# A routed expert layer beside windowed attention, first stage: normalisation moved one more group ahead of the logits, routing one slot back

### What does this kernel compute?

```python
xn = _layernorm(x)                                  # eps 1e-5
out = x + attn(xn) + ffn(xn)
# attn: t = xn; t + (windowed attention of rmsnorm(t) * g) @ Wo
# ffn:
logits = xt @ wg                                    # 8192 x 128
gates = softmax(logits); e1 = argmax(gates); e2 = argmax(without e1)
loc1, loc2 = running counts of each expert's rows   # places, 128 at most
buf[e * 128 + loc] = xt                             # gather by expert
yb = einsum("ecd,edf->ecf", buf, we)                # 128 products 128x512x512
y = g1 * yb[idx1] + g2 * yb[idx2]
```

### Which lines change?

Row statistics and factors are now made two groups ahead of the group whose logits are formed, and the normalised rows one group ahead. In slot g ACT alternates the copies of group g's transposed rows with the normalisation of group g+1, keeps group g's logits, takes the root for group g+2, and then makes identity masks and sums of group g-1. DVE ranks group g-1 first, then takes the spread of g+2, places g-1 and makes the factors of g+2. PE runs the transposes and logits of g, with the table of g-2 and the positions of g-1 between them. The normalised rows lie in two buffers (`rows` and the new `xa_odd`), one for even and one for odd groups, with a semaphore for each buffer's stores. ACT's wait on POOL's second form before it overwrites the factors is gone. Two groups of statistics are made ahead of the loops, and the last ranking comes behind them. The semaphores' declarations and the waits for all stores, which now go over both buffers, are left out here.

```diff
-        rowsT, xa1, xp1 = xT1, rows, ysb
+        rowsT, xa1, xp1 = xT1, (rows, xa_odd), ysb
         y1, y2 = rows[:, 0:2, :], rows[:, 2:4, :]
...
                         wait(sp, xa_made, n + 1)
-                        sp.dma_start(xa_rows[bass.ds(n * P, P), :], xa1[:, j, :]).then_inc(xa_out[j], 16)
+                        sp.dma_start(xa_rows[bass.ds(n * P, P), :], xa1[h][:, j, :]).then_inc(xa_out[h][j], 16)
                         wait(sp, xpx_made, n + 1)
...
                         norm_tiles(i, h + 1)
-                    count_group(i, h)
+                    if not (is_first(i) and h == 0):
+                        count_group(*group_back(i, h))
             repeated(pool, NG, norm_body)
+            count_group(NG - 1, 1)
             for j in range(TB):
-                pool.wait_ge(xa_out[j], 16 * NB)
+                for h in range(2):
+                    pool.wait_ge(xa_out[h][j], 16 * NG)
             pool.wait_ge(idx_made, 1)
...
-            def transposes(g, j):
+            def transposes(g, h, j):
                 n = g * TB + j
...
                 for k in range(KT):
-                    ins = nc.tensor.transpose(t_ps[j % 2][:, k * P:(k + 1) * P], strided(xa1[:, j, :], k), ident[:, :])
+                    ins = nc.tensor.transpose(t_ps[j % 2][:, k * P:(k + 1) * P], strided(xa1[h][:, j, :], k), ident[:, :])
                 ins.then_inc(t_done, 1)
...
-            def front(i, h, between=lambda j: None):
-                i, h = group_in_body(i, h)
+            def front(i, h, between):
                 g = i * 2 + h
-                transposes(g, 0)
+                transposes(g, h, 0)
                 for j in range(1, TB):
-                    transposes(g, j)
+                    transposes(g, h, j)
                     logits(g, h, j - 1)
...
-            front(0, 0)
-
             def norm_body(i):
                 for h in range(2):
-                    last, first = is_last(i, NG) and h == 1, is_first(i) and h == 0
                     def between(j):
-                        if j == 1 and not first:
-                            table(*group_back(i, h))
-                        if j == 2:
-                            positions(i, h)
-
-                    if last:
-                        between(1)
-                        between(2)
-                    else:
-                        front(i, h + 1, between)
+                        if j == 1 and not is_first(i):
+                            table(i - 1, h)
+                        if j == 2 and not (is_first(i) and h == 0):
+                            positions(*group_back(i, h))
+
+                    front(i, h, between)
             repeated(pe, NG, norm_body)
+            table(NG - 1, 0)
+            positions(NG - 1, 1)
             pe.wait_ge(before_step, NB * 3)
...
-            def norms(g, h, j):
-
-                n = g * TB + j
-
-                wait(act, xa_out[j], g * 16)
-                wait(act, t_done, n + 1 - TB)
-                sc.activation(xa1[:, j, :], x1[:, h, j, :], ACT.Identity, bias=nbias[:, j:j + 1], scale=inv[:, 1, j:j + 1]).then_inc(xa_made, 1)
+            def norms(i, h, j):
+
+                i, h = group_in_body(i, h)
+                g = i * 2 + h
+                if j == 0:
+                    wait(act, factors_made, g * 3 + 1)
+
+                wait(act, xa_out[h][j], i * 16)
+                wait(act, t_done, (g - 2) * TB + j + 1)
+                sc.activation(xa1[h][:, j, :], x1[:, h, j, :], ACT.Identity, bias=nbias[:, j:j + 1], scale=inv[:, 1, j:j + 1]).then_inc(xa_made, 1)
...
                 wait(act, log_made, g + 1)
-
-                wait(act, xpx_made, g * TB)
                 sc.activation(inv[:, :, :], log_ve[:, :, :], ACT.Exp, scale=-0.5).then_inc(root_made, 1)
             def front(i, h):
-                i, h = group_in_body(i, h)
                 g = i * 2 + h
-                wait(act, factors_made, g * 3 + 1)
-                norms(g, h, 0)
-                norms(g, h, 1)
                 for j in range(TB):
...
                     sc.activation(xT1[:, j % 2, :, :], t_ps[j % 2][:, :], ACT.Copy).then_inc(xT_made, 1)
-                    if j + 2 < TB:
-                        norms(g, h, j + 2)
+                    if not (is_last(i, NG) and h == 1):
+                        norms(i, h + 1, j)
                 keep_logits(g, h)
...
             root_of(0)
-            front(0, 0)
+            for j in range(TB):
+                norms(0, 0, j)
+            root_of(1)
...
                 for h in range(2):
-                    if not (is_last(i, NG) and h == 1):
-                        root_of(i * 2 + h + 1)
-                        front(i, h + 1)
-                    put_ids(i, h)
-                    sums(i, h)
+                    front(i, h)
+                    if not is_last(i, NG):
+                        root_of(i * 2 + h + 2)
+                    if not (is_first(i) and h == 0):
+                        put_ids(*group_back(i, h))
+                        sums(*group_back(i, h))
             repeated(act, NG, norm_body)
+            put_ids(NG - 1, 1)
+            sums(NG - 1, 1)
             act.wait_ge(gate_made, 1)
...
             ve_.tensor_scalar(gvec_q[:, :], gvec[:, :], SCALE, None, ALU.mult).then_inc(gvec_scaled, 1)
-            first = Chain(dve, stat_step, 0)
-            spread(0, 0, first)
-            factors(0, first)
+            for g in range(2):
+                chain = Chain(dve, stat_step, g * STATS)
+                spread(0, g, chain)
+                factors(g, chain)
...
                     g = i * 2 + h
-                    chain = Chain(dve, stat_step, (g + 1) * STATS)
-                    if not (is_last(i, NG) and h == 1):
-                        spread(i, h + 1, chain)
+                    if not (is_first(i) and h == 0):
+                        rank(*group_back(i, h))
+                    if not is_last(i, NG):
+                        chain = Chain(dve, stat_step, (g + 2) * STATS)
+                        spread(i + 1, h, chain)
                     if not (is_first(i) and h == 0):
                         place(*group_back(i, h))
-                    if not (is_last(i, NG) and h == 1):
-                        factors(g + 1, chain)
-                    rank(i, h)
+                    if not is_last(i, NG):
+                        factors(g + 2, chain)
             repeated(dve, NG, norm_body)
+            rank(NG - 1, 1)
             place(NG - 1, 1)
```

More of the change, by code:

```diff
@@ L158, in telephone_moe @@
         x1 = early_sb("x1", [P, 2, TB, D])
+        xa_odd = early_sb("xa_odd", [P, TB, D])
         bn6 = early_sb("bn6", [P, TB, 6])
@@ L224, in telephone_moe @@
         factors_made, xa_made, xpx_made = sem("factors_made"), sem("xa_made"), sem("xpx_made")
-        xa_out, xpx_out = sems("xa_out", TB), sems("xpx_out", TB)
+        xa_out, xpx_out = [sems(f"xa_out{h}_", TB) for h in range(2)], sems("xpx_out", TB)
         t_done, xT_made = sem("t_done"), sem("xT_made")
@@ L279, in routed @@
             for j in range(TB):
-                eng.wait_ge(xa_out[j], 16 * NB)
+                for h in range(2):
+                    eng.wait_ge(xa_out[h][j], 16 * NG)
                 eng.wait_ge(xpx_out[j], 16 * NB)
```

### Where does the old version spend its time?

One profiled execution on the slowest core, in us unless ns is written; L12 is line 12 of the kernel. 1 busy time (PEld: TensorE's weight loads), 2 busy tenths in 40 slices (PEclk: granted clock), 3 DMA queues, 4 the chain that ended last, 5 costly groups with the idle time before them and its releaser, 6 DMA issues.

```text
span 2045.4 us, 45975 instructions
## 1 busy us (share of the span) xinstructions
PE 1900.5 (93%) x14613; PEld 1376.1 (67%) x14628; DVE 1229.5 (60%) x2452; ACT 956.8 (47%) x3135; POOL 1080.2 (53%) x1242
## 2 busy tenths in 40 slices
PE   5666669999999999999999999999999999999997
PEld 4555545555455556777787787787887777777874
DVE  5566643322311112777787777777777777777774
ACT  4555532311111111555655555555555555555553
POOL 3333332222222220666766766766766766766765
PEclk8777779999999999999999999999999999999997
DMA  8475539999999996222212112212212212212220
GB/s 301 167 256 205 185 107 395 408 401 406 382 407 405 399 401 234 62 64 80 66 62 87 57 62 87 64 54 87 67 56 82 67 56 82 67 58 80 67 61 28
DMA packets 113131, 340.59 MB, mean 167 GB/s; under 512 B 14016, under 2 KB 14016, under 8 KB 96576
## 3 DMA queue, kind: packets, MB, share of 16 engines
q1 hardware_dynamic: 74176, 239.37, 31.0%
q0 software_dynamic: 20480, 67.13, 10.3%
q10 hardware_dynamic: 18432, 33.56, 4.3%
HBM read 256.12 MB, written 83.89 MB: 166 GB/s over the span
## 4 chain that ended last, share of the span: by engine, by line
PE 42%; issue 26%; POOL 25%; ACT 3%; DVE 2%; POOLq 1%; DMA 0%; ACTq 0%; SPq 0%; DVEq 0%
PE score_ps L685 21%; POOL probs L477 13%; PE bank L706 6%; POOL rows L503 5%; PE score_ps L604 4%; POOL v_change L488 3%; PE score_ps L676 3%; PE score_ps L595 2%; POOL pT_prev L482 2%; ACT junk_z L895 1%; PE bank L786 1%; PE score_ps L754 1%; PE bank L776 1%; PE bank L639 1%; POOLq L39 1%
## 5 line engine op out<-in xcount | busy, mean ns | idle before, releaser
L992 ACT ACTIVATE probs<-merged,nmx 128x128 f32<-128x128 f32 x1024 | 399.1, 391 | 169.6 <-DVE nmx L1260 166.1
L685 PE MATMUL score_ps<-wexp,xT 128*128 128x512 f32 x1024 | 461.6, 594 | 1.5 <-DVE xT L1160 1.5
L482 POOL TENSOR_TENSOR pT_prev<-pT_all,keep_prev 128x512 f32<-128x512 f32 x256 | 299.2, 1169 | 274.5 <-ACT pT_all L971 274.4
L477 POOL TENSOR_TENSOR probs<-probs,rsum 128x512 f32<-128x512 f32 x256 | 315.4, 1232 | 40.7 <-DVE rsum L1269 40.7
L1160 DVE COPY xT<-score_ps 128x512 f32<-128x512 f32 x128 | 88.5, 692 | 382.1 <-PE score_ps L676 381.9
L685 PEld LDWEIGHTS score_ps<-wexp,xT 128*128 128x128 f32 x1024 | 186.6, 192 | 186.4 <-issue 186.4
L706 PE MATMUL bank<-xT_hi,wqkv_hi 128*128 128x256 f32 x1024 | 299.9, 293 | 2.5 <-DVE xT_lo L1229 2.2
L971 ACT ACTIVATE pT_all<-bank 128x512 f32<-128x512 f32 x256 | 153.4, 599 | 302.2 <-PE bank L786 301.6
L706 PE MATMUL bank<-xT_hi,wqkv_lo 128*128 128x256 f32 x1024 | 289.1, 282 | 0.0
L706 PE MATMUL bank<-xT_lo,wqkv_hi 128*128 128x256 f32 x1024 | 288.6, 282 | 0.0
L919 ACT ACTIVATE ysb<-score_ps 128x512 f32<-128x512 f32 x128 | 76.4, 597 | 416.6 <-PE score_ps L685 416.6
(11 more groups left out here) (157 smaller groups left out, 3269.9 us busy)
## 6 DMA issues: line engine op xcount, KB each, us to landing
wexp<-in_L_ffn_we SPq DMA_DIRECT2D x128, 1024.0 KB, 8.0
yb_rows<-ysb ACTq DMA_DIRECT2D x128, 256.0 KB, 7.7
x<-in_L_attn_x SPq DMA_DIRECT2D x64, 256.0 KB, 4.1
xa_rows<-rows SPq DMA_DIRECT2D x64, 256.0 KB, 3.9
xpx_rows<-ysb SPq DMA_DIRECT2D x64, 256.0 KB, 4.0
xa<-xa_rows SPq DMA_DIRECT2D x32, 512.0 KB, 5.0
acc<-xpx_rows SPq DMA_DIRECT2D x64, 256.0 KB, 4.8
out<-acc SPq DMA_DIRECT2D x64, 256.0 KB, 2.2
```

Of the source, the lines that this page charges most:

```text
L477: gp.tensor_tensor(part, part, rsum[:, s % 2, :].unsqueeze(2).to_broadcast([P, 4, P]), ALU.mult).then_inc(probs_scaled, 1)
L482: gp.tensor_tensor(pT_prev[:, s % 2, :], pT_all[:, s % 2, :], keep_prev[:, :], ALU.mult).then_inc(pT_made, 1)
L685: ins = mm(y_ps[b % 2][:, :], rowsT[:, b % 2, k, :], wexp[:, b, k, :], start=(k == 0), stop=(k == KT - 1))
L992: ins = sc.activation(probs[:, s % 2, hh * P:(hh + 1) * P], merged[:, s % 2, hh * P:(hh + 1) * P], ACT.Exp, bias=nmx[:, s % 2, hh:hh + 1], ...
```

### What were the times without the change?

| quantity | before |
|---|---|
| median of 3 runs | 2047.76 us (2044.69 to 2051.71) |
| the profiled execution | 2047.92 us, span 2045.4 us |
| PE busy | 1900.5 us (93%) |
| DVE busy | 1229.5 us (60%) |
| ACT busy | 956.8 us (47%) |
| POOL busy | 1080.2 us (53%) |

### Did it help?

Faster: a run takes 1.7% less time than it did.

The changed kernel takes 2014.27 us in the median (2013.78 to 2015.19, 4 runs), beside 2046.76 us of the kernel before; the ratio is 0.983, with 0.9804 to 0.9856 as its interval. The forecast was 1998 us. The profiled execution has a span of 2012.5 us, 32.9 less than before.

The account below looks back on a forecast made before the run. The prediction took a ring through ACT and PE to bound the first stage, with no engine full. Its terms: 2048 - 47 (shorter slots) + 3 (first slot) - 6 (better clock) = 1998 us, range 1983 to 2014.

Parts of the forecast that it names:

- a ring through ACT and PE: First stage: dependent work on ACT and PE sets the 17.0 us between kept logits; the change makes it 13.9 us.
- The length of the first stretch: First stage, end of a keep to first logits: root 0.5, masks and sums 3.4, copy 0.7; 4.6 us instead of 7.8.
- The rest of the slot: First stage, first logits to the end of the next keep: taken as 9.3 us, giving a slot of 13.9 us.
- The 6 us set down for a better clock: First stage, PE: idle about 4 us instead of 6.6, faster products, up to 1 us a slot, 6 us in all.
- The start: First slot: about 3 us lost, as four tiles are normalised and a second spread is awaited before its first copy.
- DVE's ring: First stage, DVE: factors to the end of placing 12.0 us, 12.6 with the root, just under the slot.
- The ring through the stores: First stage: table, positions and ACT's longer work ring through the store queue, half a microsecond over today's slot; 2056 us, slower 0.03.
- The gain is kept whole: Expert stage: full of DMA and starting only when routing is done, so the first stage's whole gain reaches the end.

### Why was the prediction right in its direction and 16 us too low?

The kernel went from 2046.8 to 2014.3 us; forecast was 1998. **The main cause of the gain is that factors, row normalisation and the first transposes left the ring from one group's kept logits to the next.** The slot, the time between two groups' kept logits, fell from 17.1 to 14.6 us in the mean of the last 14, 35.4 us in all. From the end of a keep to the next group's first logits it took 7.8 us before and 4.6 after. With the deeper pipeline but the root taken in its old place the kernel took 2019.0 us, and with the earlier root alone, without the pipeline, 2035.2.

- **What binds.** The forecast said that no engine is full and that a ring through ACT and PE sets the slot. Right: making the stretch 3.2 us shorter shortened the slots, and DVE still had 2.3 us of idle time before its factors where the root came 3.4 us later.
- **The length of the first stretch.** The forecast left root, masks and sums, and one copy between a keep and the first logits, 4.6 us; measured 4.6.
- **The rest of the slot, from the first logits to the end of the next keep, taken as 9.3 us and unchanged: this is the term that was mis-sized.** It is 9.5 us in one slot of three and 10.1 and 11.1 in the two others, 10.1 in the mean. The slot became 14.6 us and not 13.9, 0.6 us a slot short of the forecast gain, some 8 us over 14 slots. The cause is the granted clock. Before the change PE came out of its 6.6 us of idle time into transposes and first logits at the lower level (granted clock 0.50), and was in part back at the higher one for the table (0.67; 1.50 us for its eight products in the slot read, 0.35 us each over the loop). Now the transposes stand ahead of the idle time, and what comes out of it at the lower level is first logits, table (granted clock 0.51; 1.95 us, 0.41 each over the loop), the next transposes (1.09 instead of 0.71) and in some slots the second logits (1.91 instead of 1.06), all in this stretch. Products of zeros in the 4.2 us of idle time held the clock up: 12.6 us a slot, 1987.5 us in all. So the clock costs 2.0 us a slot after the change. Before it, with the 6.6 us filled in the same way, slots of the first stage went from 17.1 to 15.4 us: 1.8. With PE filled in both kernels the rest of the slot is 8.05 us before and 7.9 after, so nothing but the clock made it longer. The clock's whole bill grew by less, 0.25 us a slot, since some 0.4 of the 3.2 us taken off the first stretch had been transposes at the lower clock: the shorter path alone is worth 2.8 us a slot, and not 3.1.
- **The 6 us set down for a better clock.** They didn't come. The step of the forecast that failed is that less idle time (4.2 instead of 6.6 us) would by itself bring the clock back sooner. The granted clock still fell in a gap of 4.2 us: the first logits behind it took 1.7 to 2.1 us in the last 14 slots, 1.8 to 2.1 before the change, and 1.16 where the gap was filled.
- **The start.** Forecast was a loss of 3 us up to the first keep, and it was 2.4. But the first interval between keeps, put down as a gain of 3.1 us, became 1.8 us longer (13.6 instead of 11.8), 4.9 us off. The third group's rows are wanted a slot earlier, and DVE waited 1.2 to 1.6 us for each of its four tiles. With the first weights loaded behind these rows the rows came 1.6 us earlier and the interval fell to 10.7 us; the other half of that gain is again the clock, 1.00 instead of 0.50 from 32 to 38 us. But a later interval grew from 14.6 to 17.3 and the kernel took 2017.4 us: the loss was moved and not taken away.
- **DVE's ring.** The forecast held that DVE has a ring of 12.6 us that needs the early root to stay under the slot. With the root put back it should have been 16.0 us, and slots were 14.7. It was a chain of 11.8 us whose end is wanted only a slot later, so it must fit into a slot and closes on nothing. This cost the forecast nothing.
- **The ring through the stores**, named as the strongest way to end slower. It didn't form: from 45 to 245 us ACT waits in the trace for PE alone, and the stores of normalised rows land 3.0 and 2.1 us after their issue instead of 3.9. POOL waited four times for stores of its second form, 10.5 us in all, beside 77 us that it waited for DVE.
- **The gain is kept whole.** Right: the last product of the first stage came 32.2 us earlier and the kernel ended 32.9 us earlier.

The terms together: 8 us over the last 14 slots, 5 from the first interval, 6 from the hoped-for better clock, less 1.6 that went better at the start and the end, make 17.4, and 17.3 is the distance between the forecast gain (49.8, from 2047.8 to 1998) and the measured one (32.5). So the errors don't cancel: all but 1.6 us of them point the same way, and the measured time lies at the upper end of the forecast range (1983 to 2014).

By the Trainium skill, page "TensorE: Matmul & The Clock Gate", section "Part 1: The HAM clock gate", "the default state is throttled, and activity releases the throttle". The traces agree: over 140 us of the loop the granted clock was 0.82 with the idle time and 0.94 with useless products in it.

### What carries over to other kernels?

When work is moved across an engine's idle time, ask what now stands first behind the gap: on PE it is this work that runs at the lower clock, and each product in the ring should be sized from rows at that level, and not from its row before the change. An idle gap on PE inside a ring is worth a trial with useless products; here they were worth nearly as much as the change (27 us beside 32.5). Look then at the whole kernel too: in one of the two trials a stage that the products don't touch became 67 us longer. A chain of work that is as long as a slot binds only if its end is awaited within the slot: look for who waits for its last instruction before adding it up as a ring.

### What did the runs show of the hardware that was not expected?

Idle time of 4.2 us in slots of 14.6 us did as much harm by the clock (2.0 us a slot) as 6.6 us in slots of 17.1 (1.8 us). In both the granted clock stood at its lower level, 0.50, when PE came out of the gap. PE's slow phase after the gap differed from slot to slot in a turn of three (slots of 15.6, 14.7 and 14.0 us) with the same work in each; with the gap filled the turn was gone (12.5 us in nearly every slot). Products of zeros into an unused bank, 3.6 us a slot, were enough to keep the granted clock at 0.94 over the loop, with only one slot of 14.6 us among them, in which the root waited 1.7 us for DVE and DVE 1.3 us for rows.

In one kernel, which differed from the kernel before only by such products in the first stage, the attention stage ran 67 us longer, with PE waiting 37.7 us in 18 places of one line for nothing that the profile shows. From 1000 to 1900 us its instruction queue moved 71 packets of 16 KB, where the kernel before moved none, and the waits that were looked at stand beside such loads. What made the loop load its code again wasn't tested, and the rest of the 67 us stays open.
